# Self attention and the last stage of a decoder layer in one block, and expert choice inside the experts' product

**Profiler page.** The page is one execution under the profiler, slowest core; times in us unless marked ns, Lnnn a source line. Parts: engine busy times, 40 slices in busy tenths (PEclk is TensorE's granted clock), DMA queues, the critical chain, the costliest instruction groups (busy, mean ns, idle before and its releaser), DMA issues. The chain is left out here.

```text
span 1556.4 us, 28131 instructions
## 1 busy us (share of the span) xinstructions
PE 1413.2 (91%) x10464; PEld 1154.7 (74%) x10464; DVE 1102.2 (71%) x2065; ACT 730.3 (47%) x1736; POOL 756.6 (49%) x573
## 2 busy tenths in 40 slices
PE   7888779999999989999997479999999999999998
PEld 5666667777777878777775358887888788888886
DVE  4335486877777787868764577878787878787864
ACT  5444466767575766666774232323232323232321
POOL 3321266767677776767676343433343434333310
PEclk9998889999999999999996689999999999999999
DMA  9998587788898988788898441212130303030000
GB/s 326 307 317 276 100 156 139 160 159 174 155 174 162 165 161 164 149 166 159 157 157 183 164 169 68 88 53 111 34 122 27 135 27 135 27 128 27 28 14 28
DMA packets 378998, 212.16 MB, mean 136 GB/s; under 512 B 337792, under 2 KB 337920, under 8 KB 375168
## 3 DMA queue, kind: packets, MB, share of 16 engines
q1 hardware_dynamic: 378880, 210.63, 56.1%
HBM read 76.37 MB, written 50.33 MB: 81 GB/s over the span
## 5 line engine op out<-in xcount | busy, mean ns | idle before, releaser
L622 POOL TENSOR_TENSOR shared<-a_probs,shared 128x768 f16<-128x768 f32 (+1 forms) x192 | 349.5, 1821 | 190.5 <-DVE shared L793 171.9
L691 ACT ACTIVATE a_probs<-a_score,a_neg_max 128x128 f32<-128x128 f32 (+3 forms) x512 | 265.0, 531 | 200.9 <-DVE a_neg_max L784 173.9
L784 DVE TENSOR_REDUCE a_neg_max<-a_score 128x2 f32<-128x256 f32 (+3 forms) x256 | 203.6, 817 | 107.8 <-PE a_score L910 107.2
L1182 POOL TENSOR_TENSOR b_probs<-b_probs,b_row_scale 128x1024 f32<-128x1024 f32 x32 | 61.2, 1914 | 207.4 <-DVE b_row_scale L1383 207.4
L936 PE MATMUL a_out_y<-a_v,a_turned 128*128 128x96 bf16 x1280 | 123.9, 212 | 19.8 <-DMA a_turned<-shared 12.9
L936 PEld LDWEIGHTS a_out_y<-a_v,a_turned 128*128 128x128 f16 x1280 | 99.9, 100 | 53.6 <-issue 34.9
L1154 POOL TENSOR_TENSOR b_rstd<-b_var,b_minus_half 128x1 f32<-128x1 f32 x64 | 35.2, 551 | 196.6 <-DVE b_var L1304 196.6
L1257 ACT ACTIVATE b_probs<-b_probs 128x1024 f32<-128x1024 f32 x32 | 33.9, 1060 | 183.6 <-DVE b_probs L1375 183.6
L937 PE MATMUL a_out_y<-a_v,a_turned 128*128 128x64 bf16 x1280 | 119.7, 197 | 0.0
L44 PE MATMUL a_gemm<-a_xt_hi,w_self_hi 128*128 128x512 f32 x256 | 111.0, 434 | 6.4 <-DVE a_yt_lo L758 4.7
L44 PE MATMUL b_score<-b_m_hi,b_xt_hi 128*128 128x512 f32 x256 | 104.9, 410 | 12.7 <-DVE b_m_lo L1339 9.1
(11 more groups left out here) (184 smaller groups left out, 3968.5 us busy)
## 6 DMA issues: line engine op xcount, KB each, us to landing
m_dram<-c_m_out SPq DMA_DIRECT2D x8, 2048.0 KB, 13.8
vw_dram<-shared SPq DMA_DIRECT2D x32, 512.0 KB, 8.4
shared<-m_dram SPq DMA_DIRECT2D x8, 2048.0 KB, 7.9
b_vw_raw<-vw_dram SPq DMA_DIRECT2D x8, 2048.0 KB, 8.0
c_w_raw<-w_group_dram SPq DMA_DIRECT2D x7, 1280.0 KB, 11.4
a_x_res<-x_dram SPq DMA_DIRECT2D x32, 256.0 KB, 3.5
x_dram<-a_x_res SPq DMA_DIRECT2D x32, 256.0 KB, 2.9
b_x<-x_dram SPq DMA_DIRECT2D x32, 256.0 KB, 2.7
```

Source lines behind the costliest of these rows:

```text
L622: nc.gpsimd.tensor_tensor(part(u, 1), probs[:, u % PROB_SLOTS, 0:2 * columns_of(u // 2)], part(u, 0), ALU.subtract).then_inc(parts_ready, 1)
L691: ins = nc.scalar.activation(probs[:, u % PROB_SLOTS, to:to + width], score[:, j, at:at + width], ACT.Exp, bias=neg_max[:, c:c + 1], accum ...
L784: ins = nc.vector.tensor_reduce(neg_max[:, c:c + 2], score[:, 2 * half:2 * half + 2, at:at + width], AX, ALU.max, negate=True)
L1182: nc.gpsimd.tensor_tensor(probs[:, :, :], probs[:, :, :], row_scale[:, :].unsqueeze(2).to_broadcast([P, XH, S]), ALU.mult).then_inc(probs_ ...
```

**Starting point.**

| | us |
|---|---|
| median of 3 executions | 1555.65 (1554.88 to 1557.47) |
| the profiled execution's own time | 1558.56 |
| its span | 1556.4 |
| TensorE busy | 1413.2 (91%) |
| VectorE busy | 1102.2 (71%) |
| ScalarE busy | 730.3 (47%) |
| GpSimd busy | 756.6 (49%) |

**Computes.**

```python
x = x + self_attention(layernorm(x))      # 16 heads of 32, causal, then Wo and bo
x = x + cross_attention(layernorm(x))     # 16 heads of 128 on 64 context tokens (width 256), masked, then Wo
x = x + experts(layernorm(x))

def experts(x, A, Bw, Wg):                # 8 experts of rank 64
    prob = softmax(einsum('nd,ed->ne', x, Wg))
    gate = argmax(prob)
    h = einsum('nd,erd->ner', x, A) * one_hot(gate, 8)[:, :, None]
    return einsum('ner,eor->no', h, Bw) * 4.0 * prob[gate]
```

**Change tried.**

- Both stages share one block, their PSUM banks and the SBUF. The last stage's engine programs become generators; self attention calls `next(then)` at chosen points and so places pieces of the last stage between its own instructions. The last stage's buffers are put at fixed addresses, some over buffers that self attention no longer needs.
- Four rounds or fewer before the end of self attention, SyncE issues the loads of x1 (four tiles), the mask, M of batch 0 (into a buffer of its own, `m_first`) and VW of batch 0. The splits of M and VW, the norms of tiles 0 to 2, the scores of tiles 0 and 1 and the softmax of tile 0 are put between the last instructions of self attention.
- M of batch 1 and the experts' weights are loaded right behind self attention's last transposing DMA.
- The gate's 8 columns stand beside the experts' first weights. Before, per tile: 4 matmuls of 16 columns, 4 of 8 columns, and 12 of 512. Now: 12 of 264 columns (half of the experts and the gate) and 12 of 256 (the other half). The gate's logits are read straight from PSUM, without the reduction of two parts.
- The output projection's weights stand in a tensor of their own.

```diff
 build():
-        with ExitStack() as inner:
-            self_attention(nc, x, self_split, bias_self, bo, x1_dram, xn, ident, vw_stored, m_dram, shared[:, :])
-        cross_attention_and_experts(nc, x1_dram, shared, m_dram, vw_dram, mask, w_experts, w_gate, out)
+        behind = cross_attention_and_experts(nc, lambda name: sem("b_" + name), x1_dram, x1_stored, shared, m_dram, vw_dram, mask, w_experts,
+                                             ident, banks, out)
+        self_attention(nc, lambda name: sem("a_" + name), x, self_split, bias_self, bo, x1_dram, x1_stored, xn, xt, ident, vw_stored,
+                       shared[:, :], banks, behind)
...
 self_attention, SyncE:
+        WEIGHTS_FREE_AT = (B - 1) * NR + 8
+                if r == WEIGHTS_FREE_AT:
+                    sp.wait_ge(gemm_full, PROJECTED)
+                    sp.wait_ge(x1_stored, TT * 16)
+                    sp.wait_ge(vw_stored, XG * 64 + 64)
+                    next(then)
-            sp.wait_ge(vw_stored, XG * 64 + 64)
             for u in range(2 * B * NR - PART_SLOTS, 2 * B * NR):
                 sp.wait_ge(turned_landed[u % TURN_SLOTS], landed(u))
-            sp.dma_start(m_raw, m_dram[0].rearrange("p g m -> p (g m)")).then_inc(m_loaded, 16)
-            store_x1(B - 1, range(TT))
-            sp.wait_ge(m_loaded, 16)
+            next(then)
+            store_x1(B - 1, [use[2] for use in LAST[2:]])
             sp.wait_ge(x1_stored, B * TT * 16)
+            next(then, None)
...
 self_attention, VectorE:
+                if r == B * NR - 3:
+                    dve.wait_ge(v_ready, 4 * B)
+                    next(then)
+                if r == B * NR - 1:
+                    next(then)
             for use in late(2 * B * NR - 1):
                 low_part(use)
             parts_hi(2 * B * NR - 1)
             outputs(B * NR - BEHIND - 1)
+            next(then)
             low_part(LAST[0])
+            next(then)
             outputs(B * NR - 2)
+            dve.wait_ge(parts_ready, 2 * B * NR)
+            next(then)
             outputs(B * NR - 1)
-            for use in LAST[1:]:
+            next(then)
+            low_part(LAST[1])
+            next(then)
+            for use in LAST[2:]:
                 low_part(use)
+            next(then, None)
...
 self_attention, TensorE:
+            whole_product(LAST[0])
+            pe.wait_ge(gemm_drained, drained(USES[NUMBER[LAST[1]] - 2]))
+            next(then)
             for u in units_of(B * NR - 2):
                 weigh(u)
-            whole_product(LAST[0])
             pe.wait_ge(probs_ready, 2 * B * NR)
-            pe.wait_ge(gemm_drained, drained(LAST[0]))
-            for use in LAST[2:]:
+            for use in LAST[4:]:
                 for k in range(KT - 1):
                     step_of_product(use, k)
+            next(then)
             for u in units_of(B * NR - 1):
                 weigh(u)
+            next(then)
             whole_product(LAST[1])
+            pe.wait_ge(y_summed, B * GROUPS)
+            for use in LAST[2:4]:
+                for k in range(KT - 1):
+                    step_of_product(use, k)
+            pe.wait_ge(gemm_drained, drained(LAST[1]))
+            next(then)
             for use in LAST[2:]:
                 step_of_product(use, KT - 1)
+            pe.wait_ge(gemm_drained, SUMMED_FREE)
+            next(then, None)
...
 cross_attention_and_experts, now generators:
+    def sync(sp):
+        for t in range(TT):
+            load_x1((0, t, t))
+        sp.dma_start(mask_u8[:, :], mask.to_broadcast([P, B * S])).then_inc(small_loaded, 16)
+        sp.dma_start(m_first[:, :], m_dram[0].rearrange("p g m -> p (g m)")).then_inc(m_first_loaded, 16)
+        load_vw(0)
+        yield
+        load_m(1)
+        sp.wait_ge(vw_lo_by_pool, len(VW_POOL))
+        sp.wait_ge(vw_lo_by_dve, len(VW_DVE))
+        sp.dma_start(vw_raw[:, :].rearrange("p (k w) -> p k w", k=KT), w_experts).then_inc(we_loaded, 16)
+        yield
+        run(sp, step)
...
+    def vector(dve):
...
+        layernorm2_moments((0, 0, 0))
+        yield
+        normalise(2, x1[:, 0, :], 0)
+        yield
+        m_low(1)
+        m_low(3)
+        yield
+        low(flat(xt2_lo), turn[0][:, :], flat(xt2_hi), xt2_hi_ready, 1, xt2_ready)
+        layernorm2_moments((0, 1, 1))
+        normalise(2, x1[:, 1, :], 1)
+        yield
+        vw_low(0, 1)
+        add_mask(0, 0)
+        low(flat(xt2_lo), turn[0][:, :], flat(xt2_hi), xt2_hi_ready, 2, xt2_ready)
+        yield
+        shift(0)
+        layernorm2_moments((0, 2, 2))
+        scale_of_rows(0, 0)
+        normalise(2, x1[:, 2, :], 2)
+        yield
+        probs_low(0)
+        yield
+        run(dve, step)
...
+    def tensor(pe):
+        turn_ahead((0, 0, 0))
+        yield
+        make_scores(0, 0, 0, 0)
+        turn_ahead((0, 1, 1))
+        yield
+        make_scores(0, 1, 1, 0)
+        yield
+        turn_probs(0, True)
+        yield
+        run(pe, step)
...
 the gate, on TensorE:
                     for k in range(KT):
-                        nc.tensor.matmul(gate[:, 0:2 * E], xt3_hi[:, k, :], wg[:, k, :, :].rearrange("p h e -> p (h e)"),
-                                         start=k == 0, stop=False)
-                        last = nc.tensor.matmul(gate[:, 0:E], xt3_lo[:, k, :], wg[:, k, 0, :], start=False, stop=k == KT - 1)
+                        last = product(nc, hid[:, 0, 0:D // 2 + E], [x[:, k, :] for x in (xt3_hi, xt3_lo)],
+                                       [w[:, k, D // 2:GATED] for w in (we_hi, we_lo)], k == 0, k == KT - 1)
                     last.then_inc(gate_full, 1)
                     for k in range(KT):
-                        last = product(nc, hid[:, :], [x[:, k, :] for x in (xt3_hi, xt3_lo)],
-                                       [w[:, k, 0:D] for w in (we_hi, we_lo)], k == 0, k == KT - 1)
+                        last = product(nc, hid[:, 1, 0:D // 2], [x[:, k, :] for x in (xt3_hi, xt3_lo)],
+                                       [w[:, k, 0:D // 2] for w in (we_hi, we_lo)], k == 0, k == KT - 1)
                     last.then_inc(hid_full, 1)
...
 choose_expert, on VectorE:
-                nc.vector.tensor_reduce(logits[:, :], gate[:, 0:2 * E].rearrange("p (k e) -> p e k", k=2), AX, ALU.add)\
-                    .then_inc(gate_step, 1)
-                dve.wait_ge(gate_step, s + 1)
-                nc.vector.tensor_reduce(gate_negmax[:, :], logits[:, :], AX, ALU.max, negate=True).then_inc(gate_max_ready, 1)
+                nc.vector.tensor_reduce(gate_negmax[:, :], logits, AX, ALU.max, negate=True).then_inc(gate_max_ready, 1)
```

More of the change, by code:

```diff
@@ L389, in self_attention @@
     V3 = 3 * HD
-    WQ, WK, WV, WO = (n * D for n in range(4))
+    WQ, WK, WV = (n * D for n in range(3))
     PROB_SLOTS, PART_SLOTS, TURN_SLOTS = 4, 4, 6
@@ L410, in self_attention @@
             BESIDE.append(unit)
-    LAST = [(B - 1, "yt", 2), (B - 1, "yt", 3)] + [(B - 1, "o", t) for t in range(TT)]
+    LAST = [(B - 1, "yt", 2), (B - 1, "yt", 3)] + [(B - 1, "o", t) for t in (3, 2, 0, 1)]
     USES = AHEAD + [use for unit in BESIDE for use, k in unit if k == 0] + LAST
@@ L553, in _ @@
         def _(sp):
+            then = behind["sync"](sp)
             def load_x(b, t):
@@ L637, in _ @@
             values_third(0, 0)
-            for r in range(B * NR + TT):
+            next(then)
+            for r in range(B * NR + BEHIND + 1):
                 b, at = divmod(r, NR)
@@ L652, in _ @@
                 if r == B * NR + 1:
-                    for t in range(TT):
+                    for t in (3, 2, 0, 1):
                         add_bias(B - 1, t)
+                if r == B * NR - 2:
+                    next(then)
+                if r == B * NR:
+                    pool.wait_ge(parts_ready, 2 * B * NR)
+                    next(then)
+                if r == B * NR + 1:
+                    next(then)
+            next(then, None)
         @block.scalar
         def _(act):
+            then = behind["scalar"](act)
             def high_part(use):
@@ L722, in _ @@
                         values_second(use)
-            for use in LAST[:2]:
-                high_part(use)
+            next(then)
+            high_part(LAST[0])
+            next(then)
+            high_part(LAST[1])
+            next(then, None)
         @block.vector
         def _(dve):
+            then = behind["vector"](dve)
             nc.vector.tensor_copy(ident_bf[:, :], ident[:, :]).then_inc(consts_ready, 1)
@@ L973, in cross_attention_and_experts @@
     MW = XG * KT * 2 * S
-    assert MW == XG * D and MW == KT * 2 * D
+    assert MW == XG * D
+    GATE = D
+    GATED = GATE + E
+    BACK = GATE + 64
+    EW = BACK + D
     def neighbour(b, t, d):
@@ new lines, in cross_attention_and_experts @@
+    ht_hi, ht_lo = (at(f"ht_{n}", PLACE[f"ht_{n}"], [P, KT, P], F32R) for n in ("hi", "lo"))
+    mask_u8 = at("mask_u8", PLACE["mask_u8"], [P, B * S], U8)
```

(158 more changed lines are left out.)

883 lines of the change are left out of this document (369 added, 514 removed).

**After the run.** New time over old: 0.9882, so faster.

| | before | after |
|---|---|---|
| median of 4 executions, us | 1555.27 (1554.15 to 1557.47) | 1535.08 (1532.58 to 1540.05) |
| span of the profiled execution, us | 1556.4 | 1533.6 |
| TensorE busy, us | 1413.2 | 1382.5 |
| VectorE busy, us | 1102.2 | 1092.7 |
| mean granted TensorE clock | 0.959 | 0.966 |

The medians are 20.2 us apart where 55 were forecast. The recorded ratio is 0.9882 with a 95% interval of 0.986 to 0.9904, which is 18.4 us (14.9 to 21.8); it is not the ratio of the medians, which is 0.9870. In the two profiled executions the first store of a finished tile starts at 954.0 us in place of 966.1, which is 12.1 us earlier; from there to the last store it is 577.0 us in place of 587.9, so the steady part gives 10.9 us. Of the 12.1 us, 2.6 lie ahead of the first early load: one group of scores of self attention starts at 815.44 after and at 818.04 before.

What follows compares the result with a forecast made beforehand. It took a chain of loads, norms and splits to bound the kernel between the stages, and TensorE the steady part. -35 + 8 - 27 = -54 us, from 1555.7 to about 1501 us; predicted 1500, range 1480 to 1519 us.

Steps and rivals of the forecast that it cites:

- the gate: Steady part, each tile: half-width products take 2.9 us against 3.72 us, saving 0.83 us per tile, 27 us over 32 tiles.
- the loads: End of self attention: early loads sharing a queue with transposing DMAs, and splits ahead of the last outputs, cost 8 us.
- the sum: Whole kernel: -35 + 8 - 27 = -54 us, from 1555.7 to about 1501 us.
- TensorE is 98% busy at full clock, so its time counts: Steady part: TensorE busy 491.62 of 500 us, so shorter products there save time; 27 us claimed over 32 tiles.
- Two rounds of distance hide part of that: End of self attention: issuing loads two rounds ahead hides part of their delay and the splits' delay, leaving 8 us.
- one shared queue: End of self attention: two 2 MB loads and x1 share one queue with the last transposing DMAs; within the 8 us charge.
- The chain between the stages: Last self attention products to first weighted sum: 50.5 us of loads, norms and splits shrink to 15 us, saving about 35.
- The case for the other side: Whole kernel: transposes held back some 25 us, splits delay outputs, no gain from half-width products; near 1560 us; slower 0.04.
- The clock: Junction of the stages: TensorE's clock should fall less, giving a little more; no size given.

**Why the prediction was wrong.**

The direction was right, the size was not: 55 us less were forecast and 20.2 us came. The main cause of the 20.2 us is in two halves. The shorter gate products gave 10.6 us, measured with the gate's change alone (1543.15 against 1553.78 us). The rest, 9.6 us, is what the overlap of the two stages leaves after 13.9 us for the loads that it put into self attention, measured with the loads alone (1567.71 against 1553.78 us), and after waits behind the junction, one of them 7 us for an x1 tile.

Three steps of the prediction failed: the gate was worth 16.4 us less than its 27, the loads cost 5.9 us more than their 8, and the sum put at nothing what lies behind the first weighted sum, where 12.2 us were lost.

1. The gate, forecast at 27 us: the wrong step was "TensorE is 98% busy at full clock, so its time counts", taken for all 32 tiles. TensorE's own time fell nearly as forecast: gate and first expert product took 3.72 us per tile, and 24 half-width products follow every 0.12 us, 2.97 us in all, 0.75 us less and 24 us over 32 tiles. But a busy share of 98% was an average over two kinds of tile. The tile that opens a batch (seven of them) took 21.3 to 21.5 us before and 21.3 to 21.4 us after, the last a little less: about 5 of the 24 us were lost there. TensorE waits in it for VectorE, and the waits grew by most of what the products had saved (in one such tile from 1.29 to 1.38 us for the norm and from 0.27 to 0.77 us for the low part of the turned hidden tile). Two norms of VectorE take 4.75 us there (4.67 us before the change) in place of 1.00 us, beside GpSimd's low parts of VW. With those low parts cut to 16 columns the tile took 18.9 us and the kernel 15.4 us less than with the change: it is this overlap that sets the tile, not TensorE. The 15.4 us are the price of the whole overlap, most of which the kernel before paid too; they are not the part of the forecast that was missed. The Trainium skill, "SBUF — State Buffer", section "Who interferes with whom", states that VectorE in a two-port mode, which a tensor_scalar can enter, and GpSimd take one pair of ports in turn for whole instructions; the trace agrees: the norms end 0.3 us behind GpSimd's two instructions of 4.90 us.
2. The usual tile gave less than 0.75 us too: it fell from 19.49 to between 18.9 and 19.3 us, and on average by 0.36 us. The low part of the turned hidden tile stands on VectorE behind the residual sum and its moments, and the gate no longer hides that. Made earlier, the usual tile took 18.75 us, 0.74 us less than before the change, but the whole kernel took 1533.45 us (20.3 us less than before, against 20.2; by the ratios to the kernel before it is 2.5 us better than the change), because in the tiles that open a batch the waits for the norm rose from 9.5 to 15.2 us in all. Most of one wait had covered another. Two usual tiles took 1 us longer than the rest, for a cause that stays open.
3. The loads, charged at 8 us: mis-sized; they cost 13.9 us. "Two rounds of distance hide part of that" held only in part. The DMA engines are already near full in self attention (their share is 0.83 in 200 to 400 us and 0.88 in 400 to 600 us of the kernel before), so 5 MB more move the transposing DMAs behind them: in 835 to 840 us they are 1.00 busy at 429 GB/s, and TensorE stands still for 17.2 us. I had also put it down to one shared queue. That is at most a small part: issued from ScalarE's queue the same loads cost 12.7 us by the medians and 9.9 us in the stretch of the profiled execution that held the 13.9 us, and they were issued some 6 us earlier there, which may be the cause of the difference. The Trainium skill, "DMA: Bandwidth & Descriptors", section "Issuing engines are not separate DMA queues", says that all issuers end on the same 16 DMA engines; these two runs agree, in that most of the cost stays.
4. The chain between the stages, forecast to give 35 us up to the first weighted sum: counted from one place of self attention ahead of the loads, the first weighted sum starts 21.7 us earlier. With the 13.9 us of the loads added that is 35.6 us by estimate, so this step was right. What the sum left out lies behind that point: to the first store only 9.5 us are left. SyncE issues in program order: the x1 tile needed next stood behind a wait for the experts' low parts and behind 2 MB of VW, and VectorE idled for 6.7 us. Issued first, the kernel took 1528.83 us, 4.8 to 6.8 us less than with the change, and 8.5 of the 12.2 us came back up to the first store. Another wait of 6.3 us for VectorE there (softmax of the second tile behind the last residual sums of self attention) is read from the trace alone and was tried by no run.
5. The case for the other side was wrong about the half-width products (every 0.16 us; they follow every 0.12 us) and half right about the loads (25 us in full; they cost 13.9 us). What the splits moved ahead of self attention's last outputs cost was not measured alone.

The clock gave little: 0.966 against 0.959 over the span. It was higher in the junction (0.95 against 0.66 in 860 to 900 us). In both kernels it fell to 0.50 (the 1.2 GHz level) when TensorE waited for turned probabilities: before, it was 0.72 in 830 to 835 us and 0.50 in 835 to 855 us; with the 17 us wait it was 0.50 in 830 to 860 us.

**What to carry to other kernels.**

Before counting an engine's saved time tile by tile, lay out the distances of successive tiles: an average of 98% can hide a quarter of tiles that another engine sets, and these gained nothing here. When loads are moved into an earlier stage, look at the share of the DMA engines there; where it was 0.85, 5 MB of loads cost some 10 to 14 us, from either of two queues. A sum over a junction has to run to the first steady tile, not to the first product. After a junction is closed, go through the order of the issuing engine again: a load that was needed last may now be needed first.

**What the runs showed of the hardware.**

- Float32 products (fp32r operands) of 256 and 264 columns followed every 0.12 us at full clock, those of 512 every 0.23 us, and those of 8 and 16 columns every 0.11 us: a product of 8 columns was hardly cheaper than one of 264.
- Two norms of 128x512 took 1.00 us in the usual tile and 4.75 us beside 4.90 us of GpSimd's subtractions.
- In a stretch with a DMA share of 0.85 (820 to 840 us of the kernel before), 5 MB of loads cost the kernel 13.9 us from SyncE's queue and 12.7 us from ScalarE's, where they were also issued some 6 us earlier.
